# Empty region tails copied within memory, semaphores merged and two steps moved in a cross-attention and expert kernel

## The chip, the cores and the metric

The kernel runs on one core of one Trainium2 chip. The metric is the device time of one execution in microseconds. Before the change three runs gave 780.77 to 789.22 us, with a median of 787.86 us.

## The reference, cut to what matters

Four sequences of 1024 tokens with 256 channels go through a cross-attention layer (16 heads over 77 context tokens) and then through a layer of 32 experts, of which each token takes six, plus a shared expert.

```python
def reference(x, ctx, mask, ...):
    x = x + xattn(layernorm(x), ctx, ctx, mask, Wq, bq, Wk, bk, Wv, bv, Wo, bo)
    x = x + ffn(layernorm(x), gate_weight, correction_bias, gate_up, down, shared...)
    return x

def ffn(x, ...):
    scores = sigmoid(x @ gate_weight.T)
    sfc = scores + correction_bias                     # 8 groups of 4 experts: the best 4 groups, in them the best 6
    combine = chosen scores, divided by their sum, times 2.5
    for e in range(32):
        out += combine[:, e] * (silu(x @ g[e].T) * (x @ u[e].T)) @ down[e].T
    return out + (silu(x @ shared_g.T) * (x @ shared_u.T)) @ shared_down.T
```

## The kernel before, in words

Tokens lie in 32 tiles of 128. Each engine has its own program; semaphores tie them together.

**The start.** SP loads the context, constants and x (eight loads of 512 KB, line 373, each with a semaphore of its own, ld_x). ScalarE's queue loads the weights of keys, values and queries and the rest (lines 555 to 564); the two loads for the value rows count on ld_v, the query weights on ld_q. TensorE makes the keys (line 706) and the value rows of three batches (lines 715, 716), waits for the first normalised tile, transposes it (line 748), makes the fourth value rows and the first queries (line 758). VectorE takes the statistics of x in three lots, given by PARTS = (0, 4, 16, 32) tiles (x_stats, line 1037).

**The tile part.** over_tiles runs 32 tiles through a pipeline of steps with fixed lags: normalise, queries, scores, softmax, values, output projection, second norm, routing. GpSimd scatters each tile's normalised rows with six indirect DMAs into `rows`, a tensor in memory with a region for each expert (line 509, a memset of a few hundred elements as a gap between two of them). SP loads the expert weights meanwhile (ld_experts, lines 388 to 401).

**The joint.** The counts of rows per expert are known after the last tile. Every expert's region is read later in blocks of 128 rows, so behind its last row 128 rows of zeros must stand: the tails. store_tails (line 326) reads the starts from `tails` into registers (line 329) and issues one copy of 128 KB per expert (line 333) from the tile padrow, which GpSimd has set to zero: 10 on SP's queue in two lots, 22 on ScalarE's in four lots, between ScalarE's four tanh for the shared expert (line 649). The first 128 rows of `rows` are zeros too; SP stores them at the start (line 380). VectorE works out which block belongs to which expert (begin_blocks, follow_blocks), SP sends that table through memory, VectorE names the blocks (name_blocks, line 1378) and reads them out (read_table, line 1383) once TensorE has summed them (line 969). In between VectorE makes the hidden values of the shared expert for the last two groups of four tiles (s_hidden, lines 1325 and 1329; s_base, line 1337). SP then loads the last four experts' down weights (line 385), whose place holds tiles until s_base is done, and waits for the table, all tails, all scatters and the gaps (lines 418 to 423).

**The pair part.** SP loads 12 blocks of 128 rows ahead (line 433) and two tables that are broadcast to all partitions (line 448). TensorE takes two blocks at a time: transpose (991), gate and up (1007), down (1019); ScalarE and VectorE copy the named expert's weights, apply silu and multiply (1438). VectorE also works out the addresses of results (address_rows, line 1391). SP stores the results into `yrows`, GpSimd gathers them per token (line 546) and VectorE adds them up (line 1464). The order on each engine's queue is the order in which the code is written.

The table names are in the chain of waits as well: line 358 is the read of the table into registers.

Of the kernel before, what the change touches and what calls it, by code (L numbers as in the profile page):

```python
# [12 lines left out]
P = 128  # L13
# [87 lines left out]
def build(nc, x, mask, wq, wk, wv, wo, bqk, bvo, ctx_t, gate_w, gate_b, egu, edn, sgu, sdn, const_in, ids_in, out):  # L101
# [7 lines left out]
    with ExitStack() as ctx:  # L109
# [167 lines left out]
        for name in ("ld_const ld_k ld_v ld_q ld_o ld_egu ld_edn ld_mask k_ps kbd_ready v_ps vrows vchunk_ps vbd_ready "  # L277
                     "top_ends bo_parts mask_ready repb_ready pad_ready probs_zero wg_free stats1_ready "
                     "gap mean1_ready norm1_ready tmp_ready var1_ready rstd1_ready "
                     "xn xT_ps xnT q_ps qT scores score_max0 score_max1 score_sub0 score_sub probs pT_ps0 pT_ps1 pT_ps2 pT0 pT1 pT2 pv o_rcp o "  # L280
                     "oT_ps oT y_ps x1 stats2 mv2 var2 rstd2 xn2 x2T_ps xn2T logits gate_exp "
                     "gate_add score sfc group expert sel rank place dest selcum "
                     "counts tail_rows cum_ps fresh pos_ps sch tab tab_st tab_ld bc_ld named sch_ps table yaddr dest2 "
                     "ld_s up_ps th hidt dn_ps sbase sg_ps shg shh sy_ps base wnorm "
                     "xeT_ps xeT gu_ps act hid laid0 laid1 ye_ps ye slotw part").split():
            sem(name)
        ld_x = [sem(f"ld_x{i}") for i in range(SB)]
# [7 lines left out]


# [29 lines left out]
        def store_tails(eng, engine, part):  # L326
            need(eng, "tail_rows", 0)
            lo, hi = TAILS[part], TAILS[part + 1]
            _, starts = nc.values_load_multi_w_load_instructions(  # L329
                tails[0:1, lo:hi], engines=(engine,), min_val=0, max_val=ROWS - P,  # L330
                skip_runtime_bounds_check_because="a region's start and its count of rows stay in this range")
            for r in starts:
                eng.dma_start(rows[bass.ds(r, P), :], padrow[:, :]).then_inc(tails_st[min(part, 2)], 16)  # L333
# [33 lines left out]
        def _(sp):  # L367
# [4 lines left out]
            for s in range(SB):  # L372
                sp.dma_start(store[:, s * B * D:(s + 1) * B * D].rearrange("p (b d) -> p b d", b=B),
                             x[:, s * P:(s + 1) * P, :].rearrange("b p d -> p b d")).then_inc(ld_x[s], 16)
                if s == 0:
                    sp.dma_start(cst[:, NFIRST:NCONST], const_in[:, NFIRST:NCONST]).then_inc(S_["ld_mask"], 16)
                    sp.dma_start(maskw[0:C, :], mask).then_inc(S_["ld_mask"], 16)
            sp.dma_start(jrow, const_in[:, NCONST:NCONST + NTB]).then_inc(S_["ld_s"], 16)
            need(sp, "pad_ready", 0)
            sp.dma_start(rows[0:P, :], padrow[:, :]).then_inc(tails_st[0], 16)  # L380
# [7 lines left out]
            def ld_experts(t, m, s):  # L388
                need(sp, "x1", t)
                if t == 0:  # L390
                    need(sp, "wg_free", 0)
# [23 lines left out]
            for s in range(SE, SB - 1):  # L415
                need(sp, "base", s - SE, 2)
                ld_down(E - NX + 4 * (s - SE))
            sp.wait_ge(S_["table"], 2)
            for q in range(3):
                sp.wait_ge(tails_st[q], 16 * ((5, 6, 22)[q]))  # L420
# [30 lines left out]
            for j in range(RX):  # L451
                ld_tile(j)
            need(sp, "base", SB - 1 - SE, 2)
# [100 lines left out]
        def _(a):  # L554
# [4 lines left out]
            a.dma_start(wq_sb[:, :, :], wq.rearrange("(k p) n -> p k n", p=P)).then_inc(S_["ld_q"], 16)  # L559
# [138 lines left out]
        def _(pe):  # L698
# [19 lines left out]
            pe.wait_ge(S_["ld_v"], 32)  # L718
# [32 lines left out]
            def q_proj(t, m, s):  # L751
                need(pe, "xnT", t)
                if t == 0:
                    pe.wait_ge(S_["ld_q"], 16)
# [275 lines left out]
        def _(v):  # L1030
# [6 lines left out]
            def x_stats(s):  # L1037
                v.wait_ge(ld_x[s], 16)
# [76 lines left out]
            def late_bias(t, m, s):  # L1115
# [7 lines left out]
                v.nop().then_inc(S_["wg_free"], 1)  # L1123
# [293 lines left out]
            s_hidden(SE + 1, 0)  # L1417
            name_blocks()
            read_table()
            for s in range(SE + 1, SB + 1):  # L1420
# [114 lines left out]
```

## Time and profile before

| | us |
|---|---|
| median of three runs | 787.86 |
| lowest and highest | 780.77, 789.22 |
| the profiled execution | 784.78 |
| its span on the core | 782.5 |
| TensorE busy | 726.1 |
| GpSimd busy | 537.8 |
| VectorE busy | 527.4 |
| ScalarE busy | 391.8 |

All times of the profile are microseconds from the start of the span. An engine's busy time is a mean over parts of the kernel with different limits, so stretches are read apart. A share of 1 of the DMA queues means that the core's 16 DMA engines moved packets all the time. The granted clock of TensorE is given as a share of 2.4 GHz; 0.50 is 1.2 GHz. A chain of waits is followed back from the last instruction; what ends last stands in it. In names, POOL is GpSimd, DVE VectorE, ACT ScalarE, PE TensorE; a q behind a name is the engine's queue of instructions that issue DMAs, read registers or wait.

### The profile page before, as it was taken

Reading aid. Unit: us, or ns where it says so; the run is one execution under the profiler, and the core shown is the slowest. Engines: PE = TensorE matmul, PEld = TensorE weight load, DVE = VectorE, ACT = ScalarE, POOL = GpSimd, SP = SyncE. Lnnn points to the kernel's source line nnn. Section 1 sums busy time; section 2 is a strip of 40 time slices with the busy share of each in tenths; the row PEclk is TensorE's granted clock in tenths of the full one; section 3 lists DMA queues with packets and bytes.
Section 4 is the critical chain, followed back from the end, with each engine's and each line's share of the span. In section 5 each row is a group of like instructions: output and inputs, shape, how many; then the busy total and the mean of one; then the engine's idle time right before and its main releaser. Section 6 shows DMA issues by size and latency. Waiting matters only on the chain.

```text
span 782.5 us, 18582 instructions
## 1 busy us (share of the span) xinstructions
PE 726.1 (93%) x5770; PEld 649.5 (83%) x5770; DVE 527.4 (67%) x1619; ACT 391.8 (50%) x832; POOL 537.8 (69%) x794
## 2 busy tenths in 40 slices
PE   6989999999999999998769999999999999999950
PEld 3779888898988898775359999999999999999940
DVE  5687777777778777775534433777767777767663
ACT  1445444544454454441026666666666666666630
POOL 0105877877887777887710006788988888998885
PEclk8799999999999999988979999999999999999995
DMA  9213344434433432221865557898888898889962
GB/s 286 94 31 115 107 122 128 129 129 137 125 103 131 130 102 75 82 84 67 268 216 187 178 172 219 246 269 270 270 268 269 268 279 263 267 255 282 270 204 74
DMA packets 113920, 140.27 MB, mean 179 GB/s; under 512 B 17104, under 2 KB 100692, under 8 KB 113825
## 3 DMA queue, kind: packets, MB, share of 16 engines
q1 hardware_dynamic: 90568, 84.75, 35.1%
q0 software_dynamic: 18432, 50.36, 21.2%
q10 hardware_dynamic: 4824, 3.99, 1.6%
q8 instruction: 48, 0.79, 0.4%
q14 instruction: 48, 0.39, 0.2%
HBM read 75.98 MB, written 63.06 MB: 178 GB/s over the span
## 4 chain that ended last, share of the span: by engine, by line
PE 47%; POOL 33%; issue 10%; DVE 3%; DMA 2%; ACTq 2%; ACT 1%; POOLq 0%; SPq 0%; DVEq 0%
PE sc_ps L1007 24%; POOL rows L509 20%; PE bank L1019 11%; POOL work L499 8%; PE sc_ps L991 6%; POOL work L546 3%; POOL rstd L519 2%; ACTq L333 1%; ACTq L329 1%; DMA store<-in_x 1%; PE sc_ps L893 1%; PE bank L758 1%; PE bank L736 1%; PE bank L812 1%; DMA rows<-padrow 1%
## 5 line engine op out<-in xcount | busy, mean ns | idle before, releaser
L1007 PE MATMUL sc_ps<-work 128*128 128x128 f32 x1792 | 220.6, 277 | 0.8 <-issue 0.8
L546 POOL DMA_INDIRECT work<-yrows,dest x192 | 189.3, 986 | 34.3 <-POOL work L499 24.0
L1007 PEld LDWEIGHTS sc_ps<-work 128*128 128x128 f32 x1792 | 211.0, 193 | 1.5 <-ACT work L661 1.1
L509 POOL DMA_INDIRECT rows<-work,dest x192 | 187.8, 978 | 34.9 <-issue 34.6
L499 POOL MEMSET work<- 128x304 f32 (+1 forms) x366 | 137.6, 376 | 80.0 <-DMA yrows<-work 76.3
L1438 DVE TENSOR_TENSOR work<-work,sc_ps 128x256 f32<-128x256 f32 x112 | 47.0, 420 | 106.4 <-ACT work L666 106.1
L1019 PE MATMUL bank<-wdn,work 128*128 x448 | 115.3, 380 | 0.1
L688 ACT ACTIVATE work<-bank 128x512 f32<-128x512 f32 x112 | 66.9, 597 | 53.3 <-PE bank L1019 52.8
L1464 DVE SCALAR_TENSOR_TENSOR work<-work 128x256 f32<-128x256 f32 x160 | 76.9, 480 | 13.5 <-DMA work<-yrows,dest 10.3
L1019 PEld LDWEIGHTS bank<-wdn,work 128*128 128x128 f32 x448 | 76.6, 191 | 6.3 <-issue 0.5
L596 ACT ACTIVATE work<-work 128x1232 f32<-128x1232 f32 x32 | 39.4, 1230 | 79.3 <-DVE work L1157 79.3
L812 PEld LDWEIGHTS bank<-work 128*128 128x128 f32 x640 | 75.9, 192 | 1.8 <-issue 0.5
L679 ACT ACTIVATE work<-wgu 128x512 f32 x112 | 70.8, 632 | 8.6 <-issue 7.3
L812 PE MATMUL bank<-work 128*128 128x51 f32 x640 | 74.7, 272 | 0.0
L666 ACT ACTIVATE work<-sc_ps 128x256 f32<-128x256 f32 x112 | 43.0, 384 | 63.2 <-PE sc_ps L1007 62.0
L991 PE MATMUL sc_ps<-cst,work 128*128 128x128 f32 x448 | 68.7, 277 | 6.2 <-DMA work<-rows 6.2
L661 ACT ACTIVATE work<-sc_ps 128x512 f32<-128x512 f32 x112 | 66.3, 592 | 14.0 <-PE sc_ps L991 14.0
L1483 DVE COPY work<-wgu 128x512 f32 x112 | 63.3, 566 | 14.2 <-issue 14.2
L991 PEld LDWEIGHTS sc_ps<-cst,work 128*128 128x128 f32 x448 | 56.6, 143 | 18.2 <-issue 6.6
L605 ACT ACTIVATE work<-bank 128x512 f32<-128x512 f32 (+1 forms) x96 | 47.2, 524 | 41.0 <-PE bank L800 40.6
L519 POOL TENSOR_TENSOR rstd<-var,cst 128x1 f32<-128x1 f32 x32 | 18.1, 566 | 69.7 <-DVE var L1193 69.6
L1149 DVE TENSOR_REDUCE mx<-sc_ps 128x8 f32<-128x616 f32 x64 | 50.7, 792 | 5.0 <-PE sc_ps L778 4.9
(168 smaller groups left out, 1101.6 us busy)
## 6 DMA issues: line engine op xcount, KB each, us to landing
work<-rows SPq DMA_DIRECT2D x224, 128.0 KB
yrows<-work SPq DMA_DIRECT2D x224, 128.0 KB
wgu<-in_egu SPq DMA_DIRECT2D x16, 512.0 KB, 4.1
store<-in_x SPq DMA_DIRECT2D x8, 512.0 KB, 10.7
wdn<-in_edn SPq DMA_DIRECT2D x8, 512.0 KB, 4.0
out<-work SPq DMA_DIRECT2D x32, 128.0 KB
rows<-work,dest POOLq DMA_INDIRECT x192, 2.5
work<-yrows,dest POOLq DMA_INDIRECT x192
```

The source lines that it names most:

```text
L499: pool.memset(dead, 0.0).then_inc(S_["gap"], 1)
L509: pool.indirect_dma_start(rows[:, :], bass.IndirectOffsetOnAxis(ap=dest[:, t, k:k + 1], axis=0), rowb[:, m, :], None).then_inc(scat[m], 16)
L546: pool.indirect_dma_start(yg[:, g % RG, :], None, yrows[0:n * P, :], bass.IndirectOffsetOnAxis(ap=dest[:, t, k:k + 1], axis=0)).then_inc(l ...
L661: a.activation(xeT[:, m % 2, :], ps8[m % 2], ACT.Copy).then_inc(S_["xeT"], 1)
L679: a.activation(wst[1][m % 2], wgu[:, bass.ds(named.pop(2 * i + 1) * 512, 512)], ACT.Copy).then_inc(S_["laid1"], 1)
L688: a.activation(ye[:, i % YP, :], ps8[6 + m % 2], ACT.Copy).then_inc(S_["ye"], 1)
L812: last = mm(pv_ps[:, n0:n0 + 3 * PV], pT[:, c, :], vbd[:, m, c, :, :].rearrange("p a b -> p (a b)"), start=c == 0, stop=c == NCH - 1, skip ...
L991: last = nc.tensor.transpose(ps8[m % 2][:, (2 * w + k) * P:(2 * w + k + 1) * P], xe[:, j % RX, k * P:(k + 1) * P], ident)
L1007: last = mm(ps8[2 + m % 2][:, (2 * w + g) * P:(2 * w + g + 1) * P], wst[w][m % 2][:, k * 2 * I + g * I:k * 2 * I + (g + 1) * I], xeT[:, m ...
L1019: last = mm(ps8[6 + m % 2][:, w * D:(w + 1) * D], hid[:, m % 2, w * P:(w + 1) * P], wdn[:, bass.ds(e * D, D)], start=True, stop=True)
L1464: v.scalar_tensor_tensor(outb[:, t % 3, :], yg[:, g % RG, :], slotw[:, t % 2, k:k + 1], so_far, ALU.mult, ALU.add).then_inc(S_["part"], 1)
L1483: v.tensor_copy(wst[0][m % 2], wgu[:, bass.ds(named.pop(2 * i) * 512, 512)]).then_inc(S_["laid0"], 1)
```

## The change

Six things change. A tail is copied from the first 128 rows of `rows`, within memory, as 16 pieces of 8 KB (before: 128 rows of 1 KB from the tile of zeros); the store of those first rows has a semaphore `empty`, and store_tails waits for it. The last down weights are issued behind the fourth row load instead of ahead of the wait for the table. VectorE names the blocks and reads the table ahead of the first half of the last shared hidden values. The eight semaphores of x become three, one for each lot of PARTS, and the statistics of each load wait for its whole lot. The query weights count on ld_v, and the value rows wait for 48 instead of 32. The semaphore wg_free, raised by a no-op behind the bias steps, goes; SP waits for the bias steps themselves.

```diff
         def store_tails(eng, engine, part):
             need(eng, "tail_rows", 0)
+            eng.wait_ge(S_["empty"], 16)
...
             for r in starts:
-                eng.dma_start(rows[bass.ds(r, P), :], padrow[:, :]).then_inc(tails_st[min(part, 2)], 16)
+                eng.dma_start(rows[bass.ds(r, P), :].rearrange("(a b) d -> a (b d)", a=16),
+                              rows[0:P, :].rearrange("(a b) d -> a (b d)", a=16)).then_inc(tails_st[min(part, 2)], 16)
...
-                             x[:, s * P:(s + 1) * P, :].rearrange("b p d -> p b d")).then_inc(ld_x[s], 16)
+                             x[:, s * P:(s + 1) * P, :].rearrange("b p d -> p b d")).then_inc(ld_x[part_of(s)], 16)
...
             need(sp, "pad_ready", 0)
-            sp.dma_start(rows[0:P, :], padrow[:, :]).then_inc(tails_st[0], 16)
+            sp.dma_start(rows[0:P, :], padrow[:, :]).then_inc(S_["empty"], 16)
...
                 if t == 0:
-                    need(sp, "wg_free", 0)
+                    sp.wait_ge(S_["bo_parts"], 9)
...
             store_tails(sp, mybir.EngineType.SP, 1)
-            for s in range(SE, SB - 1):
-                need(sp, "base", s - SE, 2)
-                ld_down(E - NX + 4 * (s - SE))
             sp.wait_ge(S_["table"], 2)
...
             for j in range(RX):
                 ld_tile(j)
+                if j == 3:
+                    for s in range(SE, SB - 1):
+                        need(sp, "base", s - SE, 2)
+                        ld_down(E - NX + 4 * (s - SE))
...
-            a.dma_start(wq_sb[:, :, :], wq.rearrange("(k p) n -> p k n", p=P)).then_inc(S_["ld_q"], 16)
+            a.dma_start(wq_sb[:, :, :], wq.rearrange("(k p) n -> p k n", p=P)).then_inc(S_["ld_v"], 16)
...
-            pe.wait_ge(S_["ld_v"], 32)
+            pe.wait_ge(S_["ld_v"], 48)
...
-                if t == 0:
-                    pe.wait_ge(S_["ld_q"], 16)
...
             def x_stats(s):
-                v.wait_ge(ld_x[s], 16)
+                part = part_of(s)
+                v.wait_ge(ld_x[part], 16 * (PARTS[part + 1] - PARTS[part]) // B)
...
-                v.nop().then_inc(S_["wg_free"], 1)
...
             s_hidden(SE, 1)
-            s_hidden(SE + 1, 0)
             name_blocks()
             read_table()
+            s_hidden(SE + 1, 0)
```

On VectorE, at the joint, the first two rows here are the hidden values of the last shared group's first half (s_hidden), then come the naming (work<-work,pc), the table and the second half, before the change:

```order
L1325 SCALAR_TENSOR_TENSOR work<-work,sc_ps 128x512 [waits shg]
L1329 SCALAR_TENSOR_TENSOR store<-work,sc_ps 128x4x128 [waits sg_ps,shh]
L1378 TENSOR_SCALAR work<-work,pc 128x224 [waits ld_s,tab_ld]
L1378 TENSOR_SCALAR work<-work,pc 128x224 x7
L1383 TENSOR_SCALAR work<-bank 1x224 [waits sch_ps]
L1385 TENSOR_SCALAR table<-work 1x224 [waits sch]
L1386 TENSOR_SCALAR table<-work 1x224
L1325 SCALAR_TENSOR_TENSOR work<-work,sc_ps 128x512 [waits shg]
L1329 SCALAR_TENSOR_TENSOR store<-work,sc_ps 128x4x128 [waits sg_ps,shh]
```

The same place after the change (line numbers are those of the changed file, four higher here):

```order
L1382 TENSOR_SCALAR work<-work,pc 128x224 [waits ld_s,tab_ld]
L1382 TENSOR_SCALAR work<-work,pc 128x224 x7
L1387 TENSOR_SCALAR work<-bank 1x224 [waits sch_ps]
L1389 TENSOR_SCALAR table<-work 1x224 [waits sch]
L1390 TENSOR_SCALAR table<-work 1x224
L1329 SCALAR_TENSOR_TENSOR work<-work,sc_ps 128x512 [waits shg]
L1333 SCALAR_TENSOR_TENSOR store<-work,sc_ps 128x4x128 [waits sg_ps,shh]
L1329 SCALAR_TENSOR_TENSOR work<-work,sc_ps 128x512 [waits shg]
L1333 SCALAR_TENSOR_TENSOR store<-work,sc_ps 128x4x128 [waits sg_ps,shh]
```

The pair of rows that waits for shg has moved behind the three rows of the table.

On SP, from the last tail (rows<-padrow) to the first row loads (work<-rows), before the change; wdn<-in_edn are the last down weights, ISA is a register step:

```order
L333 DMA rows<-padrow 128x256
L385 DMA wdn<-in_edn 128x4x256 [waits base]
L358 TENSOR_LOAD table [waits scat1,scat0,scat2,tails_st2,scat3,tails_st1,gap,tails_st0,table]
L433 ISA
L433 DMA work<-rows 128x256
L433 ISA
```

The same place after the change:

```order
L337 DMA rows<-rows 16x2048
L363 TENSOR_LOAD table [waits scat1,scat0,scat2,tails_st2,scat3,tails_st1,gap,tails_st0,table]
L435 ISA
L435 DMA work<-rows 128x256
L435 ISA
L435 DMA work<-rows 128x256
L435 ISA
L435 DMA work<-rows 128x256
L435 ISA
L435 DMA work<-rows 128x256
L390 DMA wdn<-in_edn 128x4x256 [waits base]
```

The down weights have moved from ahead of the wait for table, tails and scatters to behind the fourth row load, and the tail's copy has 16 pieces of 2048 elements out of `rows` itself.

## Rows read from the trace of the kernel before

**Rows 1.** By stretch: from:to and length, TensorE busy, clock, DMA share, GB/s

```profile
15.00:20.00 5.00, 4.62 (x15) 0.51 1.09 348
60.00:290.00 230.00, 230.00 (x2088) 1.00 0.39 121
375.00:376.00 1.00, 0.00 (x0) 1.00 0.68 228
384.00:392.00 8.00, 6.83 (x31) 1.00 0.98 330
398.00:399.00 1.00, 0.00 (x0) 1.00 1.11 403
399.00:400.00 1.00, 0.00 (x0) 1.00 0.39 136
401.00:411.00 10.00, 7.21 (x31) 0.50 0.69 218
```

**Rows 2.** Timeline of TensorE, 8.8 to 28 us

```profile
8.89 1.03 PE L715 MATMUL bank<-wdn 128*77 128x256 f32 x4
...
13.05 0.65 PE L716 MATMUL bank<-wdn,cst 1*77 1x256 f32 x2
14.58 0.44 PE L748 MATMUL bank<-cst,work 128*128 128x128 f32 x2 [0.89 <-ACT work L578]
```

**Rows 3.** Line 333, tail copies: issue ns min/median/max

```profile
L333 ACTq DMA_DIRECT2D rows<-padrow x22: 338/362/1027, 374.8 to 395.6; - x22
...
L333 SPq DMA_DIRECT2D rows<-padrow x10: 345/364/483, 374.3 to 385.8; - x10
```

**Rows 4.** SP queue: its waits over the span (total, times, longest)

```profile
SPq L422 <- DMA rows<-padrow: 5.8, 1, 5.8
```

**Rows 5.** The chain that ended last, 352 to 408 us (start, length, what)

```profile
395.59 4.43 DMA rows<-padrow
...
403.02 2.21 PE sc_ps L991 x8
```

**Rows 6.** Timeline of GpSimd, 393.3 to 396 us: the last scatter

```profile
394.68 0.96 POOL L509 DMA_INDIRECT rows<-work,dest  x1 [0.30 <-issue]
```

**Rows 7.** DMA issues over the span (last figure: median us to landing)

```profile
rows<-work,dest POOLq DMA_INDIRECT x192, 2.5
...
work<-in_wq ACTq DMA_DIRECT2D x1, 256.0 KB, 8.2
```

**Rows 8.** Timeline of all engines, 385 to 414 us

```profile
390.02 0.26 DVE L1386 TENSOR_SCALAR table<-work 1x224 int32<-1x224 int32 x1
...
396.83 0.69 DVE L1337 TENSOR_TENSOR store<-bank,work 128x512 f32<-128x512 f32 x1 [1.03 <-PE bank L906]
...
407.56 1.55 SPq L448 DMA_DIRECT2D work<-tabd  x2
...
412.48 1.03 PE L1019 MATMUL bank<-wdn,work 128*128 x4
...
413.53 1.23 DVE L1391 SCALAR_TENSOR_TENSOR work<-place,work 128x1024 f32<-128x1024 f32 x1 [2.57 <-DMA work<-tabd]
```

**Rows 9.** Timeline of ScalarE, 2.9 to 3.4 us

```profile
2.97 0.40 ACTq L559 DMA_DIRECT2D work<-in_wq  x1
```

**Rows 10.** TensorE by line, 5 to 15 us (busy us, mean ns)

```profile
L715 PE MATMUL bank<-wdn 128*77 128x256 f32 x13 | 3.6, 391 | 0.0
```

**Rows 11.** TensorE by line, 14.6 to 20 us (busy us, mean ns)

```profile
L715 PE MATMUL bank<-wdn 128*77 128x256 f32 x4 | 1.7, 578 | 0.0
```

**Rows 12.** Line 373, the loads of x

```profile
L373 SPq DMA_DIRECT2D store<-in_x x8: 395/1196/4720, 2.4 to 14.2; - x8
...
DMA to landing us min/median/max: 7.2/10.7/12.4
```

**Rows 13.** Timeline of VectorE, 15 to 24 us

```profile
15.11 4.01 DVE L1041 BATCH_NORM_STATS2 firsts<-store 128x6 f32<-128x256 f32 x12
...
23.05 0.80 DVE L1149 TENSOR_REDUCE mx<-sc_ps 128x8 f32<-128x616 f32 x1 [3.06 <-PE sc_ps L778]
```

More of the change, by code:

```diff
@@ L275, in build @@
         vchunk = [ps8[VB[c // 2]][:, (c % 2) * B * 3 * DH:(c % 2 + 1) * B * 3 * DH] for c in range(NCH)]
-        for name in ("ld_const ld_k ld_v ld_q ld_o ld_egu ld_edn ld_mask k_ps kbd_ready v_ps vrows vchunk_ps vbd_ready "
-                     "top_ends bo_parts mask_ready repb_ready pad_ready probs_zero wg_free stats1_ready "
+        for name in ("ld_const ld_k ld_v ld_o ld_egu ld_edn ld_mask k_ps kbd_ready v_ps vrows vchunk_ps vbd_ready "
+                     "top_ends bo_parts mask_ready repb_ready pad_ready probs_zero stats1_ready "
                      "gap mean1_ready norm1_ready tmp_ready var1_ready rstd1_ready "
@@ L282, in build @@
                      "gate_add score sfc group expert sel rank place dest selcum "
-                     "counts tail_rows cum_ps fresh pos_ps sch tab tab_st tab_ld bc_ld named sch_ps table yaddr dest2 "
+                     "counts tail_rows cum_ps fresh pos_ps sch tab empty tab_st tab_ld bc_ld named sch_ps table yaddr dest2 "
                      "ld_s up_ps th hidt dn_ps sbase sg_ps shg shh sy_ps base wnorm "
@@ L286, in build @@
             sem(name)
-        ld_x = [sem(f"ld_x{i}") for i in range(SB)]
+        ld_x = [sem(f"ld_x{i}") for i in range(len(PARTS) - 1)]
         scat = [sem(f"scat{i}") for i in range(4)]
@@ L294, in build, with part_of @@
         out_sts = [sem(f"out_st{i}") for i in range(3)]
+        def part_of(s):
+            return sum(s * B >= first for first in PARTS[1:])
         def need(eng, name, t, per=1):
@@ L414, in _ @@
             store_tails(sp, mybir.EngineType.SP, 1)
-            for s in range(SE, SB - 1):
-                need(sp, "base", s - SE, 2)
-                ld_down(E - NX + 4 * (s - SE))
             sp.wait_ge(S_["table"], 2)
             for q in range(3):
-                sp.wait_ge(tails_st[q], 16 * ((5, 6, 22)[q]))
+                sp.wait_ge(tails_st[q], 16 * ((4, 6, 22)[q]))
             for one in scat:
```

## The prediction

> **What bounds the kernel now.** I read the page's slices of the span first, then busy time by stretch, then the chain of waits and the SP queue's waits around the place where the slices thin out, and last the timelines of that place and of the start. The span has three long parts and two joints. In the tile part TensorE is busy without a hole (230.00 of 230 us from 60 to 290, [rows 1]), and in the pair part it goes on from pair to pair without a wait that the page lists; whatever delays the first piece of either part by a microsecond delays the end by one. So the change is worth what it does at the joints.
>
> The first joint is the start. TensorE makes the value rows of three batches from 8.89 to 13.70 us, then stands 0.89 us until the first normalised tile comes, and transposes it at 14.58 [rows 2]. From there TensorE's own work leads on.
>
> The second joint lies between the last routing tile and the first pair. ScalarE's queue has 22 tail copies to issue from 374.8 on, SP's 10 from 374.3 [rows 3]. ScalarE's copies and its tanh follow each other until the last copy is issued at 395.59; that copy lands at 400.02, SP has waited for it (5.8 us, [rows 4]), and only then does SP read the table and load the first rows, which TensorE gets at 403.02 [rows 5]. Three other things must be there too: the last of 18 scatters in a row, each 0.96 us with 0.30 before it, is issued at 394.68 [rows 6] and lands 2.5 us later [rows 7], at 397.2; the table is written by 390.28 and the last shared rows at 397.52 [rows 8]. So the tails end last, with 2.5 us of room under them.
>
> **The change part by part.** *Tails.* Bytes stay at 128 KB for each of 32 tails; the pieces become 16 of 8 KB, read from memory instead of the padding tile. Between 384 and 392 us the queues move 330 GB/s at a share of 0.98 [rows 1], so 128 KB take 0.40 us there. No row shows a copy from memory to memory. From below, it runs at the fastest stretch shown, 403 GB/s [rows 1]: 0.33 us. From above, it costs a load and a store one after the other at 330 GB/s: 0.79 us. I take 0.40, since every row of the trace that moves 128 KB while the queues are full, in either direction, lies by that, and it is the write that both kinds share. Now the end by that value. The copies' data begin at about 375.3 (a share of 0.68 in the slice 375 to 376, [rows 1]), 1.0 us after the first issue; 17 scatters of 0.40 us lie between, and about 0.6 us pass from the last byte (a share of 0.39 of the slice after 399) to the landing at 400.02. If the queues never ran dry the last tail would land at 375.3 + 6.8 + 0.6 + 32 copies = 382.7 + 32 times the copy. At 0.40 that is 395.5, earlier than the issue allows: the last issue at 395.59, 1.0 us to the first byte, 0.40 and 0.6 make 397.6. Equal to the scatter (397.2) and the shared rows (397.5), so 400.0 becomes 397.5: -2.5 us. At 0.33 it is the same, as those other two hold it. The formula meets 400.0 at 0.54 us; from there each 0.1 us costs 3.2 us, and at 0.79 the last tail lands at 408.0, +8.0 us. The issue itself I leave at its median of 362 ns with a maximum of 1027 [rows 3]; shorter lists could take 1.6 us off ScalarE's 22, but the scatter and the shared rows stay.
>
> A rule that speaks for the sum: the Trainium skill, Perfetto Trace Analysis, DMA Optimizations, says that transfers under 2 KB carry much overhead each and that gathering them into 8 KB can help a lot. The stretch at 330 GB/s is made of 1 KB rows and yet stands near the fastest stretch (403), so the trace leaves such a gain at 0.07 us a copy, and here it would be hidden under the scatter.
>
> *Last down weights.* Their 512 KB (1.6 us at 330 GB/s) leave the stretch after 393.8 and enter the one after the fourth row load. They are needed at the first down product, 412.48 [rows 8], so they have some ten microseconds after the first rows. But SP issues them (0.36 us, as a tail, [rows 3]) ahead of eight more row loads and of the two table loads at 407.56. VectorE already waits 2.57 us for those at 413.53, and its next product of hidden values, which TensorE needs for the second down product, stands behind that wait. I take the whole issue, +0.4 us, from 0 (if that product has room) to +1 (if the 512 KB push the table loads back too).
>
> *Table named earlier.* VectorE no longer waits for ScalarE's third tanh before naming; the table comes perhaps 1 to 3 us sooner than 390.28. Nothing waits for it then, as scatter and tails end 7 us later: 0. In exchange the shared rows of that tile are made behind it; their last step still waits for ScalarE's fourth tanh: 0, within 1 us either way, and hidden if they come sooner.
>
> *The query weights' semaphore.* This is the part that costs. The three value rows wait now for 48, so for the query weights too. Those are issued at 2.97 [rows 9] and land 8.2 us later [rows 7], at 11.17. The value rows began at 8.89. They take 4.81 us, so they end at 15.98 and the first transpose starts there instead of 14.58: +1.4 us, since only 0.89 us of room and the transpose's own start lie between. Behind it everything up to the tile part hangs on TensorE. That is at the full clock. The granted clock is the lower level, 0.51, from 15 to 20 us [rows 1], after a stretch in which TensorE had stood for 0.89 us; a new hole of 2.1 us just before may bring the fall ahead of the value rows. One product of such a row takes 391 ns before the fall [rows 10] and 578 after it [rows 11], so 4.81 us would become 7.1 and the loss 3.7 us. I take 2.6, the middle of 1.4 and 3.7.
>
> *The semaphores of x, the dropped no-op.* The statistics of three loads begin when the third is there, not the first. It is the fourth of eight issued between 2.4 and 14.2 us, about 5.2, and lands at most 12.4 us later [rows 12], so they begin by 17.6 instead of 15.11 and end 2.5 us later at most; VectorE's next large step starts at 23.05 after a wait of 3.06 us [rows 13], which hides that. 0, and +0.5 if that cover is 0.5 short. The later lot is used long after. The dropped no-op and the wait for "empty" (stored at the start, used after 374) are 0.
>
> The sum: -2.5 + 0.4 + 2.6 = +0.5 us. The profiled execution took 784.78 us (span 782.5 and 2.28 around it), so 785.3. The three runs shown have a median of 787.86, 3.1 above the profiled one, which lies inside their spread of 780.77 to 789.22; set on that median the forecast is 788.4 us.
>
> **Rivals.** *First, slower: copies within memory fill the queues.* If a copy that reads and writes memory costs clearly more than one that does one of them, the 32 tails and the scatters no longer fit between 375 and 398. It decides from 0.54 us a copy. For it: the queues are already at 0.98 of their time there. Against it: at 0.40 they would be done by 395.5, so there are 4.5 us of room. At 0.65, halfway between 0.54 and 0.79 rounded, the last tail lands at 403.5, +3.5 instead of -2.5; the sum is +6.5 and the time 794.4. At 0.79 it is +11.0, 798.9. The Trainium skill, DMA: Bandwidth & Descriptors, Latency and other measured facts, gives up to 214 GB/s per direction for copies of tiles of 128 x 16 KiB between tensors in memory. By that a copy takes 0.61 us, an estimate from that page, and the last tail lands at 402.2. No run here shows such a copy yet.
>
> *Second, faster: the clock.* From 401 to 411 us TensorE is busy for 7.21 us at 0.50 [rows 1], after it had stood from 396.83 at the latest (its last shared product was done, [rows 8]) to 403.02. With a shorter hole the clock may not fall, or rise sooner: up to half of 7.21, 3.6 us. If the start loses only 1.4 besides: -2.5 - 3.6 + 1.4 + 0.4 = -4.3, and 783.6. Against it: a hole of some 4 us remains.
>
> *Third: the query weights are no wait.* If they land by 9, or the 1.4 us vanish before the tile part, the sum is -2.5 + 0.4 = -2.1 and the time 785.8. Against it: the landing is the queue's own record and TensorE has no hole afterwards.
>
> **How the numbers follow.** Forecast 0.42 (its own range 785 to 791), first rival 0.33, second 0.15, third 0.10. A measurement of this kernel tells about 1% from no change, 7.9 us. Slower by that needs more than 795.7: the upper third of the first rival, 0.12 with a remainder. Faster needs less than 780: the second rival with more of the clock than that, 0.03. Within 1%: 0.85. The range for 8 in 10 is 783 to 797: it leaves out the top of the first rival and the bottom of the second.
>
> **What would show it.** Right: value rows starting at about 11.2 and the first transpose at 16 to 18.5; the last tail landing by 398 and the first rows loaded about 2.5 us earlier counted from the last routing tile; VectorE's wait for the table loads a little longer. Wrong: a share of 1 through 375 to 400 and tails landing after 400 (first rival); no lower clock after 400 (second); value rows still at 8.9 (third). A shift of the pair part's or the tile part's pace would be something that none of these holds.

## The result, and the profile after

| | before | after |
|---|---|---|
| median, measured side by side (42 runs each) | 783.54 us | 791.49 us |
| ratio, with its 95% interval | | 1.0094 [1.0076, 1.0113] |
| the profiled execution | 784.78 us | 788.54 us |
| its span | 782.5 us | 786.3 us |

The kernel became slower by 0.94%, some 7.4 us: just inside the 1% that counted as no change, and far more than the forecast's +0.5 us. The two profiled executions differ by 3.8 us. Where they lie can be read from one marker in the middle, the cast of the counts of tails on VectorE (line 1322 after, 1318 before): 373.32 us before, 377.92 us after. So +4.6 us arise ahead of it and -0.8 us behind it, and the start is where to look first. One thing must be known for the ratios further down: executions more than 1.5% above the fastest of their kernel do not count in them, which touches one kernel alone, wq_joined, where five of twelve (793.0 to 796.0 us, the profiled one among them) are left out and the median of all twelve would be 1.3% above the kernel before.

The start on TensorE, in the timeline of the kernel after:

```profile
5.22 4.25 PE L712 MATMUL bank<-wdn 128*128 128x308 f32 x8 [5.22 <-DMA bias_qk<-in_bqk]
11.92 1.38 PE L721 MATMUL bank<-wdn 128*77 128x256 f32 x4 [2.45 <-DMA work<-in_wq]
13.24 1.13 PE L722 MATMUL bank<-wdn,cst 1*77 1x256 f32 x2
14.30 1.99 PE L721 MATMUL bank<-wdn 128*77 128x256 f32 x4
...
20.26 0.69 PE L754 MATMUL bank<-cst,work 128*128 128x128 f32 x2
```

Its stretches (the numbers that matter are the last three: clock, DMA share, GB/s):

```profile
12.00:15.00 3.00, 3.00 (x8) 1.26 (x9) 2.76 (x10) 0.60 (x1) 0.57 (x1) 0.59 1.13 297
15.00:20.00 5.00, 5.00 (x12) 1.80 (x10) 1.67 (x6) 0.00 (x0) 0.00 (x0) 0.50 1.09 348
20.00:28.00 8.00, 7.28 (x26) 4.21 (x29) 3.16 (x15) 2.57 (x6) 2.28 (x1) 0.50 0.71 243
28.00:36.00 8.00, 8.00 (x42) 7.69 (x39) 4.78 (x10) 2.42 (x5) 0.00 (x0) 0.50 0.00 1
...
388.00:394.00 6.00, 4.95 (x21) 1.92 (x20) 2.79 (x9) 0.83 (x2) 4.48 (x6) 1.00 0.92 303
...
405.00:415.00 10.00, 7.23 (x31) 6.16 (x32) 1.52 (x4) 4.23 (x7) 0.00 (x0) 0.50 0.83 256
```

The value rows now wait 2.45 us for the query weights, then run at the lower level almost from the first product on, so that three of them take 8.3 us instead of 4.8 us, and the transpose of the first tile comes at 20.26 instead of 14.58 [rows 2]. The clock stays at 0.50 to 36 us and a little further; in the profile before it was at that level from 15 us [rows 1] to about 29 us. VectorE's statistics wait too, but behind them VectorE waits for TensorE anyway:

```profile
18.33 4.01 DVE L1046 BATCH_NORM_STATS2 firsts<-store 128x6 f32<-128x256 f32 x12 [3.57 <-DMA store<-in_x]
...
29.15 0.80 DVE L1153 TENSOR_REDUCE mx<-sc_ps 128x8 f32<-128x616 f32 x1 [5.92 <-PE sc_ps L782]
```

At the joint, first the issue of the tails (line 337, ns minimum, median, maximum), to be held against [rows 3]:

```profile
L337 ACTq DMA_DIRECT2D rows<-rows x22: 523/524/684, 379.6 to 399.3; - x22
...
L337 SPq DMA_DIRECT2D rows<-rows x10: 517/542/687, 379.0 to 392.1; - x10
```

ScalarE's 22 copies have a DMA queue to themselves; from 378 to 404 us its packets, MB and share of the 16 engines' time are:

```profile
q10 hardware_dynamic: 704, 2.88, 34.7%
```

Then SP's waits from 380 to 406 us, and the end of the chain of waits into the pair part, to be held against [rows 4, 5]:

```profile
SPq L424 <- DMA rows<-rows: 10.1, 1, 10.1
SPq L417 <- DMA tabd<-work: 3.7, 1, 3.7
SPq L424 <- DMA rows<-work,dest: 1.1, 1, 1.1
```

```profile
401.51 2.40 DMA rows<-work,dest
...
404.77 2.09 DMA work<-rows
407.00 2.25 PE sc_ps L995 x8
```

SP waits for the tails first and 1.1 us longer for the last scatter. That scatter, not a tail, now ends last. It begins 23.59 us behind the counts, where the last scatter of the kernel before began 21.36 us behind them [rows 6]: in this execution GpSimd has 20 scatters left to issue at the counts, in the one before 18. The first rows are loaded at 404.77, which is 26.85 us behind the counts; before it was 400.91, 27.59 us behind. The joint gave back 0.74 us. Behind it the two broadcast table loads are issued at 411.97 and come late:

```profile
418.76 1.22 DVE L1395 SCALAR_TENSOR_TENSOR work<-place,work 128x1024 f32<-128x1024 f32 x1 [3.77 <-DMA work<-tabd]
```

```profile
420.46 1.13 PE L1023 MATMUL bank<-wdn,work 128*128 x4 [0.57 <-DVE work L1442]
```

VectorE waits 3.77 us for them instead of 2.57 us [rows 8], and TensorE has a hole of 0.57 us that the kernel before does not have. From the first row load to TensorE's fifth group of gate and up products (line 1011, 16 products each) it is 20.18 us instead of 19.05. In the sum: +4.6 ahead of the counts, -0.7 at the joint, +1.1 behind it, -1.2 over the rest of the span, which I did not trace to a place: +3.8.

### The profile page after: what moved, and what is told of

The parts are those of the page before. It is cut to its first block, busy times and chain, and to the rows that moved or that the text cites. A ratio compares the mean times of both kernels' runs of the same rounds, so it can differ in the third digit from the quotient of the medians.

```text
span 786.3 us, 18587 instructions
## 1 busy us (share of the span) xinstructions
PE 730.4 (93%) x5770; PEld 651.0 (83%) x5770; DVE 527.3 (67%) x1619; ACT 392.1 (50%) x832; POOL 536.6 (68%) x794
## 4 chain that ended last, share of the span: by engine, by line
PE 49%; POOL 34%; issue 10%; DVE 3%; DMA 2%; ACT 0%; POOLq 0%; ACTq 0%; SPq 0%; DVEq 0%
PE sc_ps L1011 26%; POOL rows L515 22%; PE bank L1023 12%; POOL work L505 8%; PE sc_ps L995 6%; POOL rstd L525 2%; POOL work L552 1%; DMA work<-in_wq 1%; PE bank L721 1%; PE bank L742 1%; PE bank L722 1%; DVE firsts L1046 1%; DVE work L1161 1%; DVE mx L1153 0%; PE bank L762 0%
```

## The experiments

All ratios are to the kernel before, timed beside the kernel in question. "Counts" is the marker's time in the profiled execution, "to rows" the time from there to the first row load, "to fifth" from that load to TensorE's fifth group of gate and up products; the clock columns are the granted clock of 12 to 16, 16 to 20, 20 to 24, ... 36 to 40 us. Each row is one profiled execution, so differences of half a microsecond between two of them mean little.

```
kernel            ratio [95%]               counts  to rows  to fifth  clock, 12 to 40 us in steps of 4
before            1                         373.32  27.59    19.05     0.88 0.50 0.50 0.50 0.91 1.00 1.00
tails_copied      1.0014 [0.9984, 1.0044]   371.25  29.24    19.97     1.00 1.00 1.00 0.79 0.50 0.86 1.00
named_early       0.9983 [0.9960, 1.0006]   366.75  28.11    19.68     1.00 1.00 1.00 1.00 1.00 1.00 0.67
gap_filled        1.0009 [0.9986, 1.0032]   371.21  28.18    19.91     1.00 1.00 1.00 1.00 0.55 0.59 1.00
down_late         1.0013 [0.9983, 1.0043]   370.56  26.15    20.69     1.00 1.00 1.00 1.00 1.00 0.98 0.50
start_undone      0.9974 [0.9951, 0.9997]   369.45  26.11    19.94     1.00 1.00 1.00 0.80 0.50 0.84 1.00
x_joined          1.0042 [1.0017, 1.0067]   373.46  27.74    19.29     1.00 1.00 1.00 1.00 0.57 1.00 1.00
apart_down_early  1.0031 [1.0006, 1.0056]   375.84  28.40    19.08     1.00 1.00 1.00 0.93 0.50 0.71 1.00
wq_apart          1.0050 [1.0017, 1.0084]   373.63  26.35    20.87     1.00 1.00 1.00 0.90 0.50 0.74 1.00
hole_filled       1.0023 [0.9996, 1.0049]   375.23  26.28    19.91     1.00 1.00 1.00 1.00 0.78 0.79 1.00
wq_joined         1.0068 [1.0028, 1.0108]   379.60  27.83    19.33     0.59 0.50 0.50 0.50 0.50 0.50 0.92
after             1.0094 [1.0076, 1.0113]   377.92  26.85    20.18     0.57 0.50 0.50 0.50 0.50 0.50 0.95
down_early        1.0129 [1.0083, 1.0175]   376.73  29.06    19.21     0.66 0.50 0.50 0.50 0.50 0.78 1.00
tails_pad         1.0101 [1.0067, 1.0136]   381.53  25.62    20.30     0.63 0.50 0.50 0.50 0.50 0.50 0.50
```

**The query weights: taken out of the change, and put alone into the kernel before.**

```diff
 (wq_apart: the kernel after)
-            a.dma_start(wq_sb[:, :, :], ...).then_inc(S_["ld_v"], 16)
+            a.dma_start(wq_sb[:, :, :], ...).then_inc(S_["ld_q"], 16)
...
-            pe.wait_ge(S_["ld_v"], 48)
+            pe.wait_ge(S_["ld_v"], 32)
...
+                if t == 0:
+                    pe.wait_ge(S_["ld_q"], 16)
 (wq_joined: the kernel before, the opposite edit)
```

> The changed kernel with one part undone: the query weights have a semaphore of their own again and the value rows wait for 32. Theory (the start makes the loss): value rows start at about 9 us and the first transpose at 14 to 15 (20.26 in the changed kernel, 14.58 before); the time falls by 5 to 7 us from the changed kernel's, to a ratio of 0.998 to 1.003 to the kernel before. Rival (the joint makes it: issue of a tail copy took 524 ns instead of 362): the ratio stays at 1.006 to 1.011.

> The kernel before with this part alone: the query weights count on the value weights' semaphore and the value rows wait for 48. Theory: value rows at about 11.5, first transpose at 18 to 20.5, ratio 1.006 to 1.010. Rival (the joint makes the loss): the delay of the start is taken up before the tile part, ratio 0.999 to 1.003.

Joined alone, the semaphore makes the kernel before slower by 0.68%: value rows at 12.68 us, first transpose at 21.56, the clock at 0.50 to 36 us. Taken out of the change, the first transpose is back at 15.25 us, the clock falls 12 us or more later and the ratio goes down from 1.0094 to 1.0050. That the query weights cost a good part of the loss is shown; whether they are the largest is not, as the intervals of their 0.68% and of the 0.42% of the semaphores of x below overlap. And 0.5% is more than the joint and the pair start of that profile explain, so something else in the start had to cost as well.

**Is it the wait or the clock?** The kernel after, with six products whose result nobody reads between the keys and the value rows (the trace lists them as 12).

```diff
+            for i in range(6):
+                mm(sc_ps[:, 0, 0:B * C], wk_sb[:, 0, 0:P], ctxT[:, 0, :], start=True, stop=True)
             pe.wait_ge(S_["ld_v"], 48)
```

> The changed kernel with six more products of 128 x 308 put between the keys and the wait for the value weights; nobody reads what they write. They keep TensorE busy through the hole of 2.45 us (9.47 to 11.92). Theory (most of the start's loss is the lower clock that follows the hole): the clock stays at the upper level through the three value rows, they take 4.8 us instead of 8.3, the first transpose is at 16.5 to 17.5, ratio 1.002 to 1.006. Rival (the hole has no part in the fall of the clock): the clock falls at about 12 us as in the changed kernel, transpose at 20 or later, ratio 1.008 to 1.011.

Its timeline on TensorE:

```profile
9.53 3.39 PE L725 MATMUL sc_ps<-wdn 128*128 128x308 f32 x12
12.76 1.03 PE L721 MATMUL bank<-wdn 128*77 128x256 f32 x4
...
17.50 0.44 PE L756 MATMUL bank<-cst,work 128*128 128x128 f32 x2
```

The value rows begin 0.84 us later than in the kernel after, and the transpose comes 2.76 us sooner, since they run at the higher level all the time. The ratio is 1.0023 instead of 1.0094: 0.7%, or 5.6 us, for work that computes nothing. So it is not the later beginning of the value rows that costs most, but what follows a hole in TensorE's work, and in the profile that is the clock. That the clock is all of it is not shown: of the 44 executions of the kernel after whose clock was recorded, 10 have a mean clock of 0.960 to 0.968, as the kernel with the filled hole has (0.957 to 0.967), and yet their median is 790.7 us, against 791.5 us for the other 34.

**The semaphores of x.** Only these are joined, in the kernel before.

```diff
-        ld_x = [sem(f"ld_x{i}") for i in range(SB)]
+        ld_x = [sem(f"ld_x{i}") for i in range(len(PARTS) - 1)]
...                        (each load of x raises the one of its lot)
-                v.wait_ge(ld_x[s], 16)
+                v.wait_ge(ld_x[part], 16 * (PARTS[part + 1] - PARTS[part]) // B)
```

> The kernel before with only the semaphores of x joined (each statistics lot waits for its whole part of x). Theory (the joined semaphores cost at the start wherever TensorE is not late for another reason): the second lot of statistics begins at 18 to 18.5 us instead of 15.1 to 15.3, its twelve sums and the eight instructions behind them end 2.9 us later (23.0 instead of 20.1), and TensorE waits 3 to 4 us for VectorE before the third value chunk (line 742 in the kernel after) where it waits 0.8 to 1.1 us otherwise: +1.5 to +3 us, ratio 1.002 to 1.004. Rival (the prediction's term of nothing: VectorE waits for TensorE behind it anyway): the wait before the third chunk stays under 1.2 us and the ratio is 1.000.

VectorE and TensorE in that kernel:

```profile
16.92 4.02 DVE L1045 BATCH_NORM_STATS2 firsts<-store 128x6 f32<-128x256 f32 x12 [2.25 <-DMA store<-in_x]
...
21.76 0.80 DVE L1153 TENSOR_REDUCE mx<-sc_ps 128x8 f32<-128x616 f32 x1
```

```profile
25.52 1.57 PE L739 MATMUL bank<-wdn,cst 77*128 77x192 f32 x8 [1.94 <-DVE work L1115]
```

And where each load of x has its own semaphore (the kernel start_undone, below):

```profile
15.17 4.05 DVE L1044 BATCH_NORM_STATS2 firsts<-store 128x6 f32<-128x256 f32 x12
...
20.04 0.80 DVE L1151 TENSOR_REDUCE mx<-sc_ps 128x8 f32<-128x616 f32 x1
```

```profile
23.80 1.57 PE L739 MATMUL bank<-wdn,cst 77*128 77x192 f32 x8 [0.81 <-DVE work L1114]
```

The lot begins 1.8 us later, the softmax behind it 1.7 us later, and TensorE stands 1.1 us longer. The delays in this execution are smaller than expected; in wq_apart and apart_down_early, which have the same edit, the wait of TensorE there is 3.06 and 3.71 us, as expected. The time, +0.42%, is just above the range of the theory, and it is some 3 us, of which the 1.1 us of TensorE's wait are a third; the rest was not traced to a place. The rival, that VectorE waits for TensorE behind it anyway, is out wherever TensorE is on time.

**Both edits of the start undone, the rest of the change kept.**

```diff
 (the kernel after, with)
+        ld_x = [sem(f"ld_x{i}") for i in range(SB)]
...
+                v.wait_ge(ld_x[s], 16)
...
+            a.dma_start(wq_sb[:, :, :], ...).then_inc(S_["ld_q"], 16)
...
+            pe.wait_ge(S_["ld_v"], 32)
```

> The kernel after with both edits of the start undone (query weights and each lot of x on semaphores of their own), copied tails, naming and late down weights kept. Theory: the start is the kernel before's (second lot of statistics at 15.1 to 15.5 us, first transpose 14.5 to 15.5), so that what is left is the joint and the pair start: -0.7 to -1.3 us from the counts to the first row loads and 0 to +2 us in the pair start, ratio 0.999 to 1.002. Rival (the joint or the naming costs what the kernels with the query weights apart show): 1.003 to 1.005 as there.

The ratio is 0.9974, a little faster than the kernel before and the lowest of all that ran. So the whole loss of the change comes from the two edits in the start, about 1.2% against this kernel, and what remains of the change gains some 0.3%.

**The tails, alone and taken out.**

```diff
 (tails_copied: the kernel before; tails_pad: the kernel after, the opposite edit)
+            eng.wait_ge(S_["empty"], 16)
-                eng.dma_start(rows[bass.ds(r, P), :], padrow[:, :])...
+                eng.dma_start(rows[bass.ds(r, P), :].rearrange("(a b) d -> a (b d)", a=16),
+                              rows[0:P, :].rearrange("(a b) d -> a (b d)", a=16))...
```

The kernel tails_copied also has the store of the first rows on the semaphore `empty` and drops the no-op of the bias steps; tails_pad keeps `empty` and the wait for it.

> The kernel before with the tails alone: copied within memory in 16 pieces of 8 KB, with the semaphore for the store of the first rows (the no-op of the bias steps is dropped to make room). Theory (the tails gain 0 to 2 us in the joint and the start made the loss): start as before, ratio 0.997 to 1.002; issue of a tail about 0.52 us. Rival (copies within memory fill the queues): last tail later than 26.7 us behind the counts, ratio 1.004 or more.

> The kernel after with its tails written from the padding tile in SBUF again (the semaphore for the empty rows and its wait stay). Theory: a tail's issue takes 340 to 365 ns again instead of 524, the table's small loads land 2 us sooner (the wait for the table's store 2.4 us instead of 3.7), the table is named sooner than 16.8 us behind the counts (15.5 to 16.5), and the last tail lands later (26 to 27 us behind the counts instead of 24.9), so that first row loads start 26.8 to 28 us behind the counts instead of 26.85: 0 to +1.2 us against the kernel after, ratio to before 1.009 to 1.011. Rival (the copies cost as much in slow small loads as they give): 0 to -1 us against the kernel after.

**The last down weights, alone and taken out, and taken out together with the query weights' edit.**

```diff
 (down_late: the kernel before; down_early, apart_down_early: the kernel after, the opposite edit)
-            for s in range(SE, SB - 1):
-                need(sp, "base", s - SE, 2)
-                ld_down(E - NX + 4 * (s - SE))
             sp.wait_ge(S_["table"], 2)
...
                 ld_tile(j)
+                if j == 3:
+                    for s in range(SE, SB - 1):
+                        need(sp, "base", s - SE, 2)
+                        ld_down(E - NX + 4 * (s - SE))
```

> The kernel before with only the last down weights moved behind the fourth row load. Theory: the two table loads behind the row loads go out 0.4 to 1.3 us later than before's 407.56 (counted from the first row load: 6.65 us before, 7.1 to 8), VectorE's wait for them grows from 2.57 us to 3 to 4.5 and TensorE stalls 0 to 2 us before the second or third down projection; nothing else moves: +0.5 to +2 us, ratio 1.0005 to 1.0025. Rival (hidden): 1.000, with no stall of TensorE in the pair start. Rival (the rows that come first come sooner): the first gate product starts sooner after the first row load than before's 5.1 us, and the ratio is under 1.000.

> The kernel after with its last down weights asked for where the kernel before has them (ahead of the first row loads), all else as changed. Theory (the change's +7.4 us are the query weights' wait and the clock that falls with it, some +4 to +5; the pair start's late table loads, +1 to +2; and, against it, the copied tails, -1): the start stays as in the kernel after (first transpose 20 to 21.5 us), the joint stays (first row loads some 26 to 27 us behind the last routing tile's counts), and the pair start loses its stall at the down projection (line 1023 in the kernel after, 0.57 us there): the time is 0.5 to 2 us under the kernel after's 791.5, a ratio to before of 1.007 to 1.009. Rival (the late table loads are hidden, the whole rest lies in the start): no change against the kernel after, 1.0094. Rival (the down weights ahead of the rows hold up the first rows): slower than the kernel after by 1 us or more.

> The kernel after with the query weights on their own semaphore again and the last down weights asked for early again: what is left is the tails copied within memory, the naming ahead of the last shared rows and the joined semaphores of x. Theory: the start is that of the kernel before (value rows at 9 to 9.5 us, first transpose 14.5 to 15.5), the joint is 0.5 to 1.5 us shorter than before's 27.6 us from the counts to the first row loads, no stall in the pair start: ratio to before 0.998 to 1.001. Rival (copied tails or naming cost something, since the small table loads land later): 1.002 to 1.005, as with the down weights late (1.005 there), and then the down weights were not what kept that kernel above the kernel before.

These five kernels and the others of the table form four groups, by where the tails come from and when the down weights are asked for. The means of "to rows", "to fifth" and their sum:

```
tails from, down weights            to rows  to fifth  sum    profiles
padding tile, ahead of the rows     27.9     19.5      47.3   5
padding tile, behind the 4th load   25.9     20.5      46.4   2
within memory, ahead of the rows    28.9     19.4      48.3   3
within memory, behind the 4th load  26.4     20.2      46.6   4
```

The late down weights bring the first rows 2.0 to 2.5 us sooner, with either source of the tails, and give about 0.9 us back behind them. With the copies within memory the means are longer by 0.5 to 1.0 us, where the prediction and my expectation for tails_pad had the joint shorter. That the copies themselves do this is not shown. With the late down weights the last tail lands 24.7 and 25.3 us behind the counts from the padding tile and 24.9 to 25.2 us within memory, with the early ones 26.6 to 27.0 and 26.2 to 27.4 us, so the source of the tails makes no difference to it that can be told. What is later in these means is the last scatter. In the profiles with early down weights in which it ends last, it takes 5.3 to 6.2 us with copies within memory (three) and 4.1 to 5.3 us with tails from the padding tile (four), which speaks for a cost of the copies. But its beginning also moves, between 21.3 and 23.6 us behind the counts, with the number of scatters (18 to 20) that GpSimd still has to issue then: tails_pad had 18, the kernel after 20, and that is more than the difference of their joints.

The chains show what the down weights do. Ahead of the rows, their 512 KB lie among the last transfers to `rows`, and the one that ends last takes 4.1 to 6.2 us in the eight such profiles: before, the last tail takes 4.43 us [rows 5]; in tails_copied it is the last scatter, and it takes 6.16 us:

```profile
393.46 6.16 DMA rows<-work,dest
```

With the down weights behind the rows the transfer that ends last takes 2.3 to 3.5 us in all six profiles. In down_late it is the last tail, 2.44 us, and what is late there are the table loads:

```profile
393.38 2.44 DMA rows<-padrow
...
405.52 5.67 DMA work<-tabd
```

```profile
412.91 1.13 PE L1020 MATMUL bank<-wdn,work 128*128 x4 [0.88 <-DVE work L1439]
```

Of the two rivals for down_late, the one with rows that come sooner has the joint right, though not by the sign that it named: the first gate product comes 5.06 us behind the first row load, as before, and it is the row loads that are sooner. The theory has the late table loads and the stall of TensorE right. In the time the two cannot be told from no change (1.0013 [0.9983, 1.0043]). Neither can the copied tails alone: their last tail lands some 27.4 us behind the counts, later than 26.7, as the rival said, but the ratio of 1.0014 is the theory's. For down_early the interval [1.0083, 1.0175], from five executions, is too wide to part the cases, and the rival by which the down weights ahead of the rows hold them up is the one that its profile bears out (29.06 us to the rows instead of 26.85). apart_down_early gave 1.0031, its rival's number, but the rival's reason is not needed for it: its start still had the joined semaphores of x, which cost that much alone in x_joined.

**The naming alone.**

```diff
-            s_hidden(SE + 1, 0)
             name_blocks()
             read_table()
+            s_hidden(SE + 1, 0)
```

> The kernel before with only the naming of the tables moved ahead of the last shared rows. Theory (the path to the first rows ends with the last tail and the last scatter, not with the table): the table is read by SP sooner than 16.96 us behind the counts by 0 to 2 us, the first row loads stay 27 to 28.5 us behind the counts, and the last shared rows come later by as much as VectorE waits for the small table loads: ratio 0.999 to 1.001. Rival (the shared rows behind it come late and with them the last row tiles' base): 1.002 or more.

The last step of the table begins 16.56 us behind the counts; it was 16.70 us before. VectorE no longer waits for ScalarE there, but 3.90 us for the small table load instead. It is done with the naming 2.6 us sooner behind the counts all the same; the sums that TensorE makes of the names are not, as TensorE begins them only when its products for the shared expert are done, 12.73 us behind the counts (12.87 before):

```profile
375.52 4.03 PE L893 MATMUL sc_ps<-store,wsgu 128*128 128x512 f32 x9
...
379.48 3.19 PE L969 MATMUL bank<-work,cst 128*1 128x224 f32 x16
```

The ratio of 0.9983 has 1 in its interval. As expected, nothing to see.

**The short gap in the start of the kernel before.**

```diff
             for b in range(3):
                 v_row(b)
+            for i in range(3):
+                mm(sc_ps[:, 0, 0:B * C], wk_sb[:, 0, 0:P], ctxT[:, 0, :], start=True, stop=True)
```

> The kernel before with three more 128x308 products behind the third value row (some 0.85 us at the higher level, results not read), in the gap of 0.5 to 0.9 us in which TensorE waits for the first rows of x. Theory (short gaps of TensorE in the start decide when its clock falls, and the runs of the kernel before differ by that): the clock stays at the higher level until 24 us or later in the profile (15 us in the kernel before's profile), the runs' mean clocks gather at 0.959 to 0.968 without those of 0.951 to 0.957 that before has, and the median is 0.5 to 2 us lower: ratio 0.9975 to 0.9995. Rival (the falls come from later gaps, at 26 to 30 us, that stay): ratio 1.000 to 1.0015, with mean clocks spread as before's.

This one is inconclusive. The clock stays at the higher level to 28 us, but so it does, or nearly, in four other kernels that keep the gap, so a single profile says little. The three products took 1.82 us, twice what I had allowed, and moved the transpose from 14.6 to 16.8 us. The ratio of 1.0009 is in the rival's range, and its interval reaches into the theory's.

## Why the prediction was right in its range and wrong in its terms

The forecast was no change that can be told, +0.5 us; measured were +7.4 us. The time, 791.49 us, lies in the range and half a microsecond above the likeliest case's own. That it does is in part luck: the range reached to 797 us for the first rival, tails that fill the queues, and the loss came from the start instead. Step by step:

- **The query weights' semaphore, +2.6 us: the right mechanism, mis-sized.** That the value rows would wait for this load was read rightly; they began at 11.92 us, predicted 11.17. The bound for a clock that falls early, 3.7 us, took 7.1 us for the value rows; they took 8.3 us. And the step stopped at the transpose. The lower clock went on to 36 us, and that was charged to nobody. In the profiles the counts lie at 378.9 us on average in the four kernels that have this edit without filling products, at 370.3 us in the five that have the start as before (the kernel before, tails_copied, named_early, down_late, start_undone): 8.7 us, with the semaphores of x also joined in three of the four.
- **The base of that step was a late execution.** The profile before has its clock fall at 15 us; in the four others with the same start it fell at 24 us or later, and their counts come 2 to 6.6 us sooner. A price set on that one execution counts part of the loss as already there. That the two profiles differ by less than the runs side by side has two parts: the profiled execution before is 1.2 us above the median of its 42 runs, the one after 3.0 us under its own.
- **The semaphores of x, 0: wrong alone, open for the whole.** The cover named, VectorE's wait of 3.06 us behind the statistics [rows 13], was there because TensorE was running at the lower level in that execution. In start_undone and named_early that wait is absent, and alone the edit costs 0.42%. The statistics begin at 18.33 us in the kernel after, past the latest time that the step allowed, 17.6. There TensorE is late and VectorE waits 5.92 us, which covers that again in this profile; the kernel after with this edit alone taken out was not run, so what it costs in the whole is not shown.
- **The tails, -2.5 us: wrong.** The size of a copy was right: 303 GB/s at a share of 0.92 from 388 to 394 us is 0.40 us for 128 KB at a full share. That stretch holds scatters too; ScalarE's 22 copies by themselves took 34.7% of the 26 us from 378 to 404 us for 2.88 MB, which is 0.41 us each. But the step took the issue time as unchanged, or shorter, and it went from 362 to 524 ns; the small load of the table behind the copies landed 3.7 us after its issue instead of 1.8. And it took the last scatter as fixed, landing at 397.2 us, 23.9 us behind the counts; it landed 26.0 us behind them and ended last. The last tail did land 1.8 us sooner behind the counts, but it does so with either source where the down weights are late. Where the tails alone were changed, the first rows came later, not sooner.
- **The last down weights, +0.4 us: the wrong sign at the joint.** What was looked at was the place they went to. What they left was not: 512 KB among the last tails and scatters, for which SP waits. Their going is the gain of 2.0 to 2.5 us at the joint. The late table loads that the step named are there as well, 0.9 us on average.
- **The naming, 0:** the price as predicted, the way not. The table was to come 1 to 3 us sooner; alone it came 0.14 us sooner, since TensorE's sums wait for TensorE's own earlier work.

Of the rivals, the first is out by its price: 0.41 us a copy, where it needed 0.54. From 379 to 403 us the share of the queues lies between 0.67 and 0.98 by stretch, and the last tail landed 24.9 us behind the counts, 26.7 us before. The Trainium skill, DMA: Bandwidth & Descriptors, Latency and other measured facts, gives up to 214 GB/s per direction for copies of tiles of 128 x 16 KiB between tensors in memory; this trace shows 303 GB/s in a stretch that is mostly such copies, in 16 pieces of 8 KB and with scatters beside them, so the measured number decides. The second is out: the clock is 0.50 again from 405 to 415 us, with 7.23 us of TensorE's work in it, as before [rows 1]. The third is out by the 2.45 us of wait.

What stays open: the -1.2 us behind the pair start in the one profile; what else than the clock makes the kernel after slow in the executions whose mean clock is high; why GpSimd has 18 to 20 scatters left at the counts; and a kernel with tails from the padding tile, late down weights, early naming and the old start was not run, though by the sums of the groups (46.4 and 46.6 us) it should be level with start_undone.

## What to carry to other kernels

A joined semaphore makes a consumer wait for the later load, and here 2.45 us of such a wait on TensorE cost more than twice that, 5.6 us, with a clock that fell behind it, so look at the granted clock on both sides of any wait that you add. When a transfer is moved, look at what it leaves as well as at where it goes: a load of 512 KB that nobody waits for held up the tails and scatters that everybody waited for. And take the cover of a hidden step from more than one execution: a wait that is there only because another engine was slow that time covers nothing the next time.

## What the runs showed of the hardware that was not expected

- A copy of 128 KB within memory in 16 pieces of 8 KB takes longer to issue than one of 128 rows of 1 KB from SBUF: 524 ns against 362 ns on ScalarE's queue, 542 against 364 ns on SP's. Its data move about as fast: ScalarE's 22 copies took 0.41 us each after the change. Where the pieces were of 1 KB, the queues moved 128 KB in 0.40 us at a share of 0.98 [rows 1].
- Among such copies a load of 8 KB (the small load of the table) landed 3.7 us after its issue, 1.8 us in the kernel before; in tails_copied it was 4.0 us, in tails_pad 1.9 us.
- The same start does not run alike each time: in five profiles of it the clock fell at 15, 24 to 28 (twice), about 36 and about 37 us, and the time of the counts moved by 6.6 us with it. Of this spread I know no cause; filling one short gap did not show one.
- The 10 executions of the kernel after with a mean clock of 0.960 to 0.968, as most of the kernel before have, have spans of 785.7 to 793.9 us. No trace was taken of one of these, so what they wait for is open.
